# Pooled attention and a mixture of experts on eight cores: other step orders for all engines, and expert shares stored four times in DRAM

**Trace summary.** How to read it: one execution, slowest core, us unless ns; L and a number is a source line. 1 busy time by engine, 2 the same in 40 slices (tenths; PEclk the granted TensorE clock), 3 DMA queues, 4 the chain that set the end, 5 groups by cost and what they waited for, 6 DMA issues and landing times.

```text
span 313.2 us, 4723 instructions; the slowest of 8 cores (300.0 to 313.2 us)
## 1 busy us (share of the span) xinstructions
PE 260.5 (83%) x1380; PEld 171.2 (55%) x1380; DVE 198.0 (63%) x478; ACT 171.8 (55%) x388; POOL 113.9 (36%) x228
## 2 busy tenths in 40 slices
...
GB/s 148 280 329 263 0 1 2 1 0 0 2 2 0 1 1 82 160 62 214 184 149 143 130 214 111 152 192 110 186 130 186 177 116 199 143 175 178 121 233 92
...
## 3 DMA queue, kind: packets, MB, share of 16 engines
q1 hardware_dynamic: 12344, 37.86, 50.7%
...
## 4 chain that ended last, share of the span: by engine, by line
PE 20%; issue 19%; POOL 19%; DMA 17%; DVE 10%; ACT 8%; SPq 6%; POOLq 0%; DVEq 0%
DMA prob<-rows 11%; POOL rstd L1437 5%; POOL uts L1444 4%; PE ps L1249 3%; DMA prob<-in_b 3%; DVE prob L1420 3%; SPq L1527 2%; PE ps L528 2%; DVE negmax L1082 2%; DMA early<-rows 2%; PE ps L1271 2%; POOL early L1155 2%; PE ps L701 2%; ACT uts L1300 2%; ACT ps L1327 2%
## 5 line engine op out<-in xcount | busy, mean ns | idle before, releaser
L1327 ACT ACTIVATE ps<-ps,b 128x448 f32<-128x448 f32 x112 | 64.8, 606 | 25.3 <-PE ps L1249 24.6
L1249 PE MATMUL ps<-us,w1h 128*128 128x448 f32 x112 | 52.2, 466 | 20.9 <-DVE prob L1420 20.9
L1271 PE MATMUL ps<-prob,w 128*64 128x448 f32 x224 | 57.2, 598 | 2.9 <-DVE prob L1420 2.9
L1249 PEld LDWEIGHTS ps<-us,w1h 128*128 128x128 f32 x112 | 23.3, 208 | 52.3 <-issue 50.0
L1420 DVE TENSOR_TENSOR prob<-ps,prob 128x448 f32<-128x448 f32 x56 | 33.0, 616 | 26.9 <-DMA prob<-rows 22.5
L1249 PE MATMUL ps<-us,w1l 128*128 128x448 f32 x112 | 44.4, 396 | 0.0
L1420 DVE TENSOR_TENSOR prob<-ps,early 128x448 f32<-128x448 f32 x56 | 33.0, 617 | 17.9 <-ACT ps L1327 7.7
L1444 POOL TENSOR_TENSOR uts<-sq,uts 112x512 fp32r<-112x512 f32 x14 | 18.0, 1285 | 22.9 <-ACT uts L1300 22.9
L1271 PEld LDWEIGHTS ps<-prob,w 128*64 128x64 f32 x224 | 14.1, 142 | 21.8 <-issue 12.0
L890 ACT ACTIVATE prob<-ps 119x512 f32<-119x512 f32 (+1 forms) x32 | 17.6, 596 | 15.1 <-PE ps L535 15.0
L1249 PEld LDWEIGHTS ps<-us,w1l 128*128 128x128 f32 x112 | 23.8, 213 | 0.7
...
...
## 6 DMA issues: line engine op xcount, KB each, us to landing
...
```

The source lines that it names most:

```text
L1249: i = pe.matmul(bank(P_Z[u % 4], 128, CHUNK), w[:, 128 * e:128 * e + 128], us[:, c % RING, b, :], start=(w is w1h), stop=(w is w1l))
L1271: pe.matmul(ps[C * b:C * b + C, P_Y, 0:CHUNK], w2[:, e, :], hidc[:, u % HIDC, :], start=False, stop=(e == EPAIRS - 1), skip_group_check=Tr ...
L1327: act.activation(z, z, ACT.Gelu, bias=b1[:, u // 2:u // 2 + 1]).then_inc(hid_ready, 1)
```

**Old kernel.**

- median time: 312.31 us (311.93 to 312.68, 2 runs)
- the profiled execution, its own time: 315.02 us
- span of its slowest core: 313.2 us
- spans of the eight cores: 300.0 to 313.2 us
- PE (TensorE matmul) busy: 260.5 us, 83%
- DVE (VectorE) busy: 198.0 us, 63%
- ACT (ScalarE) busy: 171.8 us, 55%
- POOL (GpSimd) busy: 113.9 us, 36%
- DMA, share of 16 engines: 50.7%, 37.86 MB
- chain that ended last, largest line: DMA prob<-rows, 11%
- a spread, issue to landing: 448 KB, 7.3 and 7.4 us (median)

**Computes.**

```python
# x: (32, 64, 56, 56) float32
x = x + _L0_conv_ref(_ln_c(x), ...)      # pooled attention, resized back to 56 x 56
t = _to_tokens(x)                        # (32, 3136, 64)
t = t + _L0_ffn_ref(_ln_t(t), ...)       # the mixture of experts below
x = _from_tokens(t, x)

# _L0_ffn_ref, on N tokens of 64 numbers, 8 experts, the best 2 taken
probs = jax.nn.softmax(logits, axis=-1)  # logits = tokens @ router_w.T
rw, re = jax.lax.top_k(probs, TOP_K)
rw = rw / jnp.maximum(rw.sum(-1, keepdims=True), 1e-12)
combine = jnp.zeros((N, E), tokens.dtype).at[jnp.arange(N)[:, None], re].set(rw)
out = tokens
for e in range(E):
    h = jax.nn.gelu(tokens @ w1[e] + b1[e], approximate=False)
    y = h @ w2[e] + b2[e]
    out = out + combine[:, e:e + 1] * y
```

**Modification.** The scratch tensor `rows` in DRAM gets four copies of the shares. A store is now four transfers a chunk in place of two, each of which writes four experts of one image to all four copies; a spread reads 16 partitions' worth from each copy in place of 64 from one. All step orders are new. In the loop, `rows` of the next chunk stands ahead of the fourth `first` of a chunk, where it stood behind the fifth; the loop's `out` transfers go further behind their chunk.

```diff
+COPIES = 4
...
 BODY_PE = [
-    ("first", 2, 3), ("open", 2), ("first", 2, 4), ("rows", 3), ("first", 2, 5), ("second", 2, 0), ("first", 2, 6),
-    ("first", 2, 7), ("resize", 5), ("second", 2, 1), ("first", 3, 0), ("first", 3, 1), ("back", 4), ("second", 2, 2),
-    ("second", 2, 3), ("centre2", 5), ("first", 3, 2),
+    ("first", 1, 7), ("second", 1, 0), ("second", 1, 1), ("first", 2, 0), ("first", 2, 1), ("back", 3),
+    ("second", 1, 2), ("second", 1, 3), ("centre2", 4), ("first", 2, 2), ("rows", 3), ("first", 2, 3), ("open", 2),
+    ("first", 2, 4), ("first", 2, 5), ("resize", 5), ("first", 2, 6),
 ]
 BODY_ACT = [
-    ("gelu", 2, 1), ("tokens", 3, 1), ("tanh", 3), ("pair", 3), ("square2", 4), ("gelu", 2, 2), ("gelu", 2, 3),
-    ("shares", 3), ("gelu", 2, 4), ("gelu", 2, 5), ("high", 4), ("gelu", 2, 6), ("gelu", 2, 7), ("gelu", 3, 0),
-    ("tokens", 4, 0),
+    ("gelu", 3, 0), ("gelu", 3, 1), ("square2", 5), ("gelu", 3, 2), ("shares", 4), ("gelu", 3, 3), ("gelu", 3, 4),
+    ("gelu", 3, 5), ("high", 5), ("gelu", 3, 6), ("gelu", 3, 7), ("tokens", 5, 0), ("tanh", 5), ("pair", 5),
+    ("tokens", 5, 1),
 ]
 BODY_DVE = [
-    ("weigh", 1, 7), ("top", 3, 5), ("attention", 4), ("split_attention", 5), ("y", 1), ("weigh", 2, 0),
-    ("weigh", 2, 1), ("ssq2", 4), ("weigh", 2, 2), ("top", 4, 0), ("weigh", 2, 3), ("top", 4, 1),
-    ("scale_tokens", 4, 0), ("scale_tokens", 4, 1), ("top", 4, 2), ("weigh", 2, 4), ("weigh", 2, 5), ("top", 4, 3),
-    ("weigh", 2, 6), ("top", 4, 4),
+    ("attention", 4), ("split_attention", 5), ("y", 1), ("weigh", 2, 0), ("weigh", 2, 1), ("ssq2", 4), ("top", 4, 0),
+    ("weigh", 2, 2), ("top", 4, 1), ("weigh", 2, 3), ("scale_tokens", 4, 0), ("scale_tokens", 4, 1), ("top", 4, 2),
+    ("weigh", 2, 4), ("weigh", 2, 5), ("top", 4, 3), ("top", 4, 4), ("top", 4, 5), ("weigh", 2, 6), ("weigh", 2, 7),
 ]
 BODY_POOL = [
-    ("low", 1), ("gap", 1), ("expert_shares", 1), ("scale", 2),
+    ("scale", 3), ("low", 3), ("gap", 3), ("expert_shares", 3),
 ]
 BODY_SP = [
-    ("spread", 3, 0), ("spread", 3, 1), ("store", 4), ("out", 1),
+    ("store", 5), ("out", -1), ("spread", 5, 0), ("spread", 5, 1),
 ]
...
-    rows_dram = nc.dram_tensor("rows", [2, 2, UNITS * CHUNK], F32).ap()
+    rows_dram = nc.dram_tensor("rows", [2, COPIES, 2, UNITS * CHUNK], F32).ap()
...
-            after(act, stored, 32 * (c - 1))
+            after(act, stored, 64 * (c - 1))
...
                 for b in range(2):
                     first = 64 + EXPERTS * b
-                    sp.dma_start(rows_dram[slot].rearrange("o (e b n) -> e o b n", b=2, n=CHUNK)[:, :, b, :],
-                                 exact[first:first + EXPERTS, slot, :]).then_inc(stored, 16)
+                    for odd in range(2):
+                        sp.dma_start(rows_dram[slot, :, odd, :].rearrange("r (e b n) -> e r b n", b=2, n=CHUNK)[:, :, b, :],
+                                     exact[first + odd:first + odd + 7:2, slot, :].unsqueeze(1)
+                                     .broadcast_to([4, COPIES, CHUNK])).then_inc(stored, 16)
...
-                sp.wait_ge(stored, 32 * (c + 1))
+                sp.wait_ge(stored, 64 * (c + 1))
                 for odd in range(2):
                     sp.dma_start(weights[slot][64 * odd:64 * odd + 64, 4 * half:4 * half + 4, :]
                                  .rearrange("p u n -> p (u n)"),
-                                 rows_dram[slot, odd, 4 * half * CHUNK:(4 * half + 4) * CHUNK].partition_broadcast(64)
+                                 rows_dram[slot, :, odd, 4 * half * CHUNK:(4 * half + 4) * CHUNK].unsqueeze(1)
+                                 .broadcast_to([COPIES, 64 // COPIES, 4 * CHUNK])
                                  ).then_inc(weights_ready[slot][half], 16)
```

More of the change, by code:

```diff
@@ L137 @@
     ("center", 0, 0), ("center", 0, 1), ("center", 0, 2), ("center", 0, 3), ("center", 0, 4), ("normalize", 0, 0),
[L138 to L166, removed]
@@ L167 @@
-    ("open", 3), ("first", 3, 6), ("second", 3, 0), ("second", 3, 1), ("first", 3, 7), ("resize", 6), ("first", 4, 0),
-    ("back", 5), ("first", 4, 1), ("second", 3, 2), ("second", 3, 3), ("centre2", 6), ("first", 4, 2),
+    ("center", 0, 5), ("normalize", 0, 1), ("center", 0, 6), ("normalize", 0, 2), ("center", 1, 0), ("center", 1, 1),
+    ("normalize", 0, 3), ("normalize", 0, 4), ("normalize", 0, 5), ("normalize", 0, 6), ("normalize", 1, 0),
+    ("normalize", 1, 1), ("center", 1, 2), ("center", 1, 3), ("center", 1, 4), ("gcen", 0), ("gvar", 0),
@@ new lines @@
+    ("center", 1, 5), ("normalize", 1, 2), ("center", 1, 6), ("normalize", 1, 3), ("value", 0), ("proj", 0),
+    ("normalize", 1, 4), ("normalize", 1, 5), ("sel", 0, 0), ("normalize", 1, 6), ("score", 0, 0, 0),
+    ("score", 0, 0, 1), ("sel", 0, 1), ("score", 0, 0, 2), ("score", 0, 0, 3), ("score", 0, 0, 4), ("score", 0, 0, 5),
+    ("score", 0, 0, 6), ("score", 0, 0, 7), ("score", 0, 1, 0), ("shift", 0, 0), ("score", 0, 1, 1),
+    ("score", 0, 1, 2), ("exp", 0, 0, 0), ("exp", 0, 0, 1), ("score", 0, 1, 3), ("exp", 0, 0, 2), ("score", 0, 1, 4),
@@ new lines @@
+    ("exp", 0, 0, 3), ("score", 0, 1, 5), ("exp", 0, 0, 4), ("score", 0, 1, 6), ("exp", 0, 0, 5), ("score", 0, 1, 7),
+    ("exp", 0, 0, 6), ("exp", 0, 0, 7), ("gcen", 1), ("shift", 0, 1), ("gvar", 1), ("pv", 0, 0, 0), ("exp", 0, 1, 0),
+    ("exp", 0, 1, 1), ("pv", 0, 0, 1), ("exp", 0, 1, 2), ("exp", 0, 1, 3), ("proj", 1), ("value", 1),
+    ("exp", 0, 1, 4), ("exp", 0, 1, 5), ("sel", 1, 0), ("exp", 0, 1, 6), ("exp", 0, 1, 7), ("score", 1, 0, 0),
+    ("score", 1, 0, 1), ("pv", 0, 1, 0), ("pv", 0, 1, 1), ("score", 1, 0, 2), ("score", 1, 0, 3), ("score", 1, 0, 4),
@@ new lines @@
+    ("sel", 1, 1), ("score", 1, 0, 5), ("score", 1, 0, 6), ("router", 0, 0), ("score", 1, 0, 7), ("score", 1, 1, 0),
+    ("score", 1, 1, 1), ("shift", 1, 0), ("oproj", 0), ("exp", 1, 0, 0), ("score", 1, 1, 2), ("score", 1, 1, 3),
+    ("exp", 1, 0, 1), ("exp", 1, 0, 2), ("exp", 1, 0, 3), ("score", 1, 1, 4), ("score", 1, 1, 5), ("resize", 0),
+    ("score", 1, 1, 6), ("score", 1, 1, 7), ("resize", 1), ("centre2", 0), ("exp", 1, 0, 4), ("exp", 1, 0, 5),
+    ("shift", 1, 1), ("exp", 1, 0, 6), ("exp", 1, 0, 7), ("exp", 1, 1, 0), ("exp", 1, 1, 1), ("exp", 1, 1, 2),
@@ new lines @@
+    ("exp", 1, 1, 3), ("exp", 1, 1, 4), ("pv", 1, 0, 0), ("back", 0), ("pv", 1, 0, 1), ("centre2", 1), ("rows", 0),
+    ("exp", 1, 1, 5), ("exp", 1, 1, 6), ("open", 0), ("resize", 2), ("exp", 1, 1, 7), ("pv", 1, 1, 0),
+    ("pv", 1, 1, 1), ("back", 1), ("first", 0, 0), ("first", 0, 1), ("first", 0, 2), ("centre2", 2), ("rows", 1),
+    ("first", 0, 3), ("first", 0, 4), ("first", 0, 5), ("second", 0, 0), ("resize", 3), ("first", 0, 6),
+    ("first", 0, 7), ("second", 0, 1), ("back", 2), ("first", 1, 0), ("first", 1, 1), ("first", 1, 2), ("centre2", 3),
@@ new lines @@
+    ("first", 1, 3), ("second", 0, 2), ("second", 0, 3), ("rows", 2), ("first", 1, 4), ("first", 1, 5), ("open", 1),
+    ("first", 1, 6), ("second", 1, 0), ("second", 1, 1), ("oproj", 1), ("back", 3), ("first", 1, 7), ("resize", 4),
+    ("first", 2, 0), ("second", 1, 2), ("first", 2, 1), ("centre2", 4), ("first", 2, 2), ("first", 2, 3), ("rows", 3),
+    ("first", 2, 4), ("second", 1, 3), ("first", 2, 5), ("first", 2, 6), ("resize", 5), ("first", 2, 7), ("open", 2),
+    ("second", 2, 0), ("second", 2, 1), ("first", 3, 0), ("first", 3, 1), ("back", 4), ("second", 2, 2),
@@ L169 @@
+    ("centre2", 5), ("second", 2, 3), ("first", 3, 2), ("rows", 4), ("first", 3, 3), ("open", 3), ("first", 3, 4),
+    ("first", 3, 5), ("resize", 6), ("first", 3, 6),
 ]
@@ L171 @@
     ("sq", 0, 0), ("sq", 0, 1), ("stat", 0, 0), ("stat", 0, 1), ("sq", 0, 2), ("sq", 0, 3), ("stat", 0, 2),
[L172 to L195, removed]
@@ L196 @@
-    ("gelu", 2, 6), ("gelu", 2, 7), ("high", 4), ("gelu", 3, 0), ("tokens", 4, 0), ("tokens", 4, 1), ("tanh", 4),
-    ("pair", 4), ("gelu", 3, 1), ("square2", 5), ("gelu", 3, 2), ("gelu", 3, 3), ("shares", 4), ("gelu", 3, 4),
-    ("gelu", 3, 5), ("high", 5), ("gelu", 3, 6), ("gelu", 3, 7), ("gelu", 4, 0), ("tokens", 5, 0),
+    ("stat", 0, 3), ("sq", 0, 4), ("sq", 0, 5), ("stat", 0, 4), ("stat", 0, 5), ("sq", 0, 6), ("sq", 1, 0),
+    ("sq", 1, 1), ("stat", 0, 6), ("stat", 1, 0), ("evac", 0), ("plane", 0, 0), ("small_plane", 0, 0),
@@ new lines @@
+    ("small_plane", 0, 1), ("stat", 1, 1), ("plane", 0, 1), ("small_plane", 0, 2), ("plane", 0, 2), ("plane", 0, 3),
+    ("small_plane", 0, 3), ("small_plane", 0, 4), ("small_plane", 0, 5), ("small_plane", 0, 6), ("plane", 0, 4),
+    ("small_plane", 0, 7), ("plane", 0, 5), ("plane", 0, 6), ("plane", 0, 7), ("sq", 1, 2), ("small_plane", 0, 8),
+    ("plane", 0, 8), ("sq", 1, 3), ("stat", 1, 2), ("sq", 1, 4), ("gsq", 0), ("stat", 1, 3), ("stat", 1, 4),
+    ("grs", 0), ("sq", 1, 5), ("sq", 1, 6), ("stat", 1, 5), ("stat", 1, 6), ("split", 0), ("qk", 0, 0), ("val", 0),
@@ new lines @@
```

(97 more changed lines are left out.)

7 lines of the change are left out of this document (4 added, 3 removed).

**Predicted.** The prediction took the loop to be bound by bringing expert shares round through DRAM, not by an engine's work. Twelve periods at 1.1 us less gave 312.3 - 13 + 1.3 = 300.6 us; predicted 301 us, range 292 to 311.

**After the run.**

| | before | changed |
|---|---|---|
| median time | 312.97 us (10 runs) | 485.69 us (482.55 to 486.75, 11 runs) |
| span of the slowest core | 313.2 us | 485.1 us |
| PE busy | 83% | 60% |
| DMA, share of 16 engines | 50.7% | 24.5% |
| packets, MB | 12368, 38.15 | 12481, 39.36 |

What follows compares the result with a forecast made beforehand.

Steps and rivals of the forecast that it cites:

- the loop's circle: In the loop over chunks: weighing to store, spread and landing through DRAM takes 13.7 us, near the 13.3 us period.
- the spread at 0.6 + 6.5: In the new loop's circle: 0.6 us to the spread's second issue, then 6.5 us to land.
- the store's term: In the new loop's circle: the doubled store takes 2.7 + 1.3 us, the latter for two more issues.
- the strongest way to no gain: Routing through GpSimd fills the period, or added stores eat the transposes' gain: 311 us; within 2% had chance 0.21.
- the shares' transposes: In TensorE's loop order, moved ahead of the fourth first-layer product: period 13.3 to some 12.2 us, 13 us less.
- TensorE's busy share: In the loop: 83% of a 13.3 us period, taken as 11.0 us of TensorE's work per chunk.
- the 11.4 us that its own circle asked for: Loop period needed to fit 14.6 us into two periods less one 8.2 us burst of weighing.
- two more issues at 0.65 us: In each chunk's store: 1.3 us more latency, unhidden in the last chunk and added once to the sum.
- reading from four places "may" be faster: In the loop's spreads: four copies may make reading faster, by an amount that no row shows.

**Why the prediction was wrong.**

Predicted were 301 us, 292 to 311, with a chance of 0.07 for slower by over 2%. Measured were 485.69 us.

**The main cause: the new read is dealt over four of the sixteen DMA engines.** The source of the spread (the read that brings a chunk's expert shares from DRAM onto 64 partitions each) was written with the four copies outermost, 4 x 16 x 1792. With that its last transfer landed after 22 to 24 us, before after 7.2, and while it was in flight the DMA engines were busy for a share of 0.25, four of sixteen; the loop's period, from one chunk to the next, rose from some 13 to 25.4 us. With the same bytes from the same addresses but the repeat of 16 outermost (16 x 4 x 1792) the share in flight was 1.02, a spread took 6.8 us, and the kernel 309.28 us. With eight copies outermost the share in flight was 0.51 and the time 410.02 us (one run), though more was stored. The old orders with the new transfers took 498.41 us (one run). The second part of the loss is the store behind the spread: a spread may go only when its chunk's store has landed, and SyncE stood 185.7 us waiting for stores, before 18.0 us. The trace doesn't name the engines; that there are four is read from the shares, and that a store waits behind a spread on the same ones from a store that let the next spread go only at 278.51, 1.1 us after the spread ahead of it had landed at 277.42. The Trainium skill, "DMA: Bandwidth & Descriptors", section "Why a DMA increments its semaphore by 16 and not by 1", states the rule: for a DMA issued by SyncE the number of engines is the largest up to 16 that divides the count of the slowest dimension longer than 1 on both sides, and they are the lowest-numbered ones. By that rule it is 4 for the changed spread, 8 with eight copies outermost, 16 with the repeat outermost, and 4 for every store of these three kernels; the shares in flight of 0.25, 0.51 and 1.02 agree.

**The step that failed** is a term in the prediction's sum for the loop's circle (shares transposed, stored, spread, and multiplied in by VectorE, the weighing, on which the next transposes wait): "the spread at 0.6 + 6.5", 0.6 us to the second issue and 6.5 us from issue to landing; measured were 22 to 24 us in place of the 6.5. With it failed the store's term, 2.7 + 1.3 us from its issue to the spread's: measured were 17.7 us (260.81 to 278.51). I asked whether four copies read faster, found no row on it, and put the old time in, a little less. I took for granted that a transfer of the same size and packets uses the same engines. The diff alone showed that the shape had changed, from 64 repeats of one row to a leading count of 4, and a term that rested on the engines' number should have been asked about that. My rivals had the same hole: the strongest way to no gain, 311 us, spoke of the chain that picks the experts and of store issues, and neither the range nor the 0.07 had a slower read in it.

**The orders: right in kind, too small in size.** The prediction said that the shares' transposes, placed ahead of the first product that waits for the weighing, would shorten the period from 13.3 to 12.2 us and give 13 us. With the new orders and the old transfers the kernel took 291.06 us, a ratio of 0.931, so 21 us; the period was 11.9 us where it had been 13.7 by the same measure. TensorE was busy 133.68 us of a stretch of 145 us there, at a granted clock of 0.98; in the same stretch before it was busy 127.82 us at 0.93. All lists changed at once, so how much of the 21 us is the transposes' new place was not tried. Two sizes of that step can be read off. The prediction took TensorE's busy share from the whole span, 83%; in the loop it was 127.82 of 145 us, 88%, so 12.1 us of a period of 13.7, and with the higher clock it was 11.0 us of 11.9. And it raised the 11.4 us that its own circle asked for (10.8 us without the added stores) to 12.2 us; in the kernel of 291 us, which lacks them, the chain went from one store to the next, two chunks on, in 22.9 and 22.2 us, 11.1 to 11.5 a chunk.

**The stores: the cost was named and then nearly left out.** The prediction had two more issues at 0.65 us, 1.3 us a chunk, but held that they fit into the slack, 11.4 us asked against 12.2 us, and put only 1.3 us once into the sum. With four one-copy stores in place of two, all else as in the kernel of 291 us, the ratio rose from 0.931 to 0.972, some 12.8 us or 1 us a chunk. There was little or no slack: the chain of the 291 us kernel goes, once in two chunks, from the shares' last copy on ScalarE through the store (0.64 and 1.91 us) and the spread (7.02 us) to the weighing, so what a store takes longer lengthens the circle. The 12.8 us hold the longer issuing (2.42 us a chunk in place of 1.31) and a longer landing (22.0 us of waits in place of 17.5); they were not taken apart. Another 5 us went to writing three more copies, by the medians; the intervals of these two ratios overlap.

**The copies themselves:** that reading from four places "may" be faster stayed an open term. With four stored and one read the kernel took 309.11 us, with all four read over sixteen engines 309.28 us; a spread landed in 7.4 and 6.8 us. If they make a read faster, the kernel's time does not show it.

Added up from the ratios: 313 us before, 21 us less for the orders, 13 us more for two more store issues, 5 us more for the copies written, nothing for reading them, 176 us more for reading over four engines: 486 us. Each term is the difference between two neighbouring kernels, so the sum closes by itself and proves none of them.
